# Ten of 25 tiles are picked by TensorE instead of nine, GpSimd multiplies six of the others, and fourteen tiles are summed from two parts

## What was changed

- `PICKED` goes from 9 to 10, so that GpSimd gathers 15 tiles a slot. Its landing waits come at tiles 5 and 12, and behind each of them it multiplies three gathered tiles with their features, from the sixth slot of a layer on. VectorE leaves these six tiles out.
- Fourteen tiles (6 to 19) are summed from two parts instead of seven (0 to 6). VectorE multiplies these first, into one buffer, and the other five tiles after the mask that makes the upper parts. ScalarE copies the upper parts to SBUF for TensorE and, in four rounds of 504 elements, to one PSUM buffer. VectorE subtracts each round from there, between its first picks of the next slot.
- ScalarE copies the rows in three pieces instead of one. Buffers are laid out anew, and the transposed sums move from bank 1 to bank 0.

```diff
@@ -14,23 +14,26 @@
 U8 = mybir.dt.uint8
 
 TILES = 25
-PICKED = 9
+PICKED = 10
 FETCHED = TILES - PICKED
 FOLD = 4
 FOLD_BITS = 2
 BANKS = 4
 SLOTS = 5
 PAIR = 2
-CUT = 7
+CUT = 14
+ROUNDS = 4
 QUAD = 4
-PARTS = (slice(0, 5), slice(5, 9))
+PARTS = (slice(0, 5), slice(5, 10))
 HALF = 5
 KEYS = 3
 TURNS = 3
-RESTS = (4, 12)
+RESTS = (5, 12)
+EARLY = 6
+LEAD = SLOTS
 WIN = 112
 NODE_P = 125
-ROOM = 3
+ROOM = 4
 SUB = 4
 EPS = 1e-5
 
...
@@ -86,15 +89,30 @@
         idx = [sb(f"idx{u}", [P, FETCHED], I32) for u in range(SLOTS)]
         ea = [sb(f"ea{u}", [P, TILES, F]) for u in range(SLOTS)]
 
-        xp = [sb(f"xp{i}", [P, TILES, D + FD]) for i in range(PAIR)]
+        WIDTH = D + FD
+        CUTS, WHOLES = CUT * WIDTH, (TILES - CUT) * WIDTH
+        ROUND = CUTS // ROUNDS
+        SPLIT = slice(EARLY, EARLY + CUT)
+        LATE = slice(EARLY + CUT, TILES)
+        EACH = EARLY // len(RESTS)
+        assert EARLY == EACH * len(RESTS) and all(EACH * (i + 1) <= r for i, r in enumerate(RESTS))
+        assert FETCHED <= SPLIT.stop <= FETCHED + PARTS[0].stop
+        assert CUTS % ROUNDS == 0 and ROUND <= 512
+        xbig = sb("xbig", [P, CUTS + PAIR * WHOLES])
+        xs = xbig[:, 0:CUTS].rearrange("p (a b) -> p a b", b=WIDTH)
+        xw = [xbig[:, CUTS + i * WHOLES:CUTS + (i + 1) * WHOLES].rearrange("p (a b) -> p a b", b=WIDTH)
+              for i in range(PAIR)]
+        x_far = xbig[:, 0:CUTS + WHOLES].rearrange("p (a b) -> p a b", b=WIDTH)
         hot = [sb(f"hot{i}", [P, TILES, WIN], F32R) for i in range(PAIR)]
 
 
-        cut_room = sb("cut_room", [P, ROOM, SUB * NODE_P])
-        xcut = cut_room[:].rearrange("p a b -> p (a b)")[:, 0:CUT * (D + FD)].rearrange("p (a b) -> p a b", b=D + FD)
-        xparts = sb("xparts", [P, CUT, 2, D + FD], F32R)
+        cut_room = sb("cut_room", [P, CUTS])
+        xcut = cut_room[:]
+        assert ROOM * SUB * NODE_P <= CUTS
+        xparts = sb("xparts", [P, 2, CUT, WIDTH], F32R)
...
@@ -192,7 +211,10 @@
         p_z = bank[0][0:WIN, 0:D + FD]
         p_agg = bank[2][0:D, 0:QUAD * WIN].rearrange("d (q w) -> d q w", w=WIN)
         p_parts = bank[0][0:WIN, 0:2 * (D + FD)]
-        p_zT, p_zxT = bank[1][:, 0:WIN], bank[1][0:D, WIN:2 * WIN]
+        Z_T = 2 * (D + FD)
+        assert Z_T + 2 * WIN <= 512
+        p_zT, p_zxT = bank[0][:, Z_T:Z_T + WIN], bank[0][0:D, Z_T + WIN:Z_T + 2 * WIN]
+        p_cut = bank[1][:, 0:ROUND]
         p_sel = [bank[3 + i][:, 0:SELW] for i in range(BANKS)]
         p_t = [bank[i][0:NODE_P, 0:SUB * D].rearrange("p (m d) -> p m d", d=D) for i in range(TURNS)]
         WIDE = TILES * F
...
@@ -296,6 +321,10 @@
 
             return layer * QUADS + g // QUAD
 
+        def early_to(layer, g):
+
+            return len(RESTS) * (layer * (G - LEAD) + max(0, g - LEAD + 1))
+
         def ends_quad(g):
 
             return g % QUAD == QUAD - 1 or g == G - 1
@@ -357,6 +386,9 @@
             def load_edges(layer, b, u):
 
                 sp.wait_ge(s_prod, layer * G + b * SLOTS + (u + 1))
+                early = early_to(layer, (b - 1) * SLOTS + u) if b else early_to(layer - 1, G - SLOTS + u) if layer else 0
+                if early:
+                    sp.wait_ge(s_early, early)
                 g = bass.ds(b * SLOTS + u, 1)
                 sp.dma_start(idx[u][:], src_f[g, :, :].rearrange("g p j -> (g p) j")).then_inc(s_idx[u], 16)
                 sp.dma_start(ea[u][:, cols_f, :], ea_f[g, :, :, :]
...
+
+                k = layer * G + b * SLOTS + u
+                here = slice(i * EACH, (i + 1) * EACH)
+                pool.wait_ge(s_seg, k + CREDIT - 1)
+                nc.gpsimd.tensor_tensor(
+                    xw[k % PAIR][:, here, D:D + FD].rearrange("p j (f d) -> p j f d", d=D),
+                    xg[u][:, here, :].unsqueeze(2).to_broadcast([P, EACH, F, D]),
+                    ea[u][:, here, :].unsqueeze(3).to_broadcast([P, EACH, F, D]), ALU.mult).then_inc(s_early, 1)
 
             def gather(layer):
 
@@ -440,6 +482,8 @@
                         for j in range(FETCHED):
                             if j in RESTS:
                                 pool.wait_ge(s_gath[u], (layer * BODIES + b) * (16 * FETCHED) + 16 * j)
+                                if b * SLOTS + u >= LEAD:
+                                    multiply_early(layer, b, u, RESTS.index(j))
                             pool.indirect_dma_start(
                                 out=xg[u][:, j, :], out_offset=None, in_=table[:, :],
                                 in_offset=bass.IndirectOffsetOnAxis(ap=idx[u][:, j:j + 1], axis=0),
...
@@ -585,8 +629,9 @@
                     rel.unsqueeze(2).to_broadcast([P, TILES, WIN]), ALU.is_equal)
 
             def products(buf, rows_of, features):
-                xj = rows_of.unsqueeze(2).to_broadcast([P, TILES, F, D])
-                ef = features.unsqueeze(3).to_broadcast([P, TILES, F, D])
+                tiles = buf.shape[1]
+                xj = rows_of.unsqueeze(2).to_broadcast([P, tiles, F, D])
+                ef = features.unsqueeze(3).to_broadcast([P, tiles, F, D])
                 return nc.vector.tensor_tensor(
                     buf[:, :, D:D + FD].rearrange("p j (f d) -> p j f d", d=D), xj, ef, ALU.mult)
 
...
@@ -623,7 +668,7 @@
                     fine[:, g * PICKED:(g + 1) * PICKED].unsqueeze(2).to_broadcast([P, PICKED, FINE]),
                     ALU.is_equal).then_inc(s_mask, 1)
 
-            def take_picks(layer, b, u, half):
+            def take_picks(layer, b, u, half, lower_of=None):
 
 
                 k = layer * G + b * SLOTS + u
@@ -636,36 +681,48 @@
                         spread[:, t - t0, :, :],
                         mask[k % PAIR][:, t, :].unsqueeze(1).to_broadcast([P, D, FINE]),
                         p_sel[t % BANKS].rearrange("p (d f) -> p d f", d=D), ALU.mult).then_inc(s_taken, 1)
+                    if lower_of is not None and t < ROUNDS:
+                        take_lower(lower_of, t)
                 dve.wait_ge(s_taken, k * PICKED + (t1 + PICKED))
                 nc.vector.tensor_reduce(xg[u % SLOTS][:, FETCHED + t0:FETCHED + t1, :],
                                         spread[:, 0:t1 - t0, :, :], AX_X, ALU.add).then_inc(s_xg, 1)
 
-            def multiply(layer, b, u):
+            def multiply_split(layer, b, u):
 
                 k = layer * G + b * SLOTS + u
                 body = layer * BODIES + b
                 dve.wait_ge(s_ea, k + 1)
                 dve.wait_ge(s_gath[u], body * (16 * FETCHED) + 16 * FETCHED)
-
+                dve.wait_ge(s_xg, k * 2 + 1)
+                if k:
+                    dve.wait_ge(s_lower, ROUNDS * k)
+                products(xs, xg[u][:, SPLIT, :], p_ea[k % PAIR][:, SPLIT, :]).then_inc(s_first_prod, 1)
+
+            def multiply_whole(layer, b, u):
+
+                k = layer * G + b * SLOTS + u
                 dve.wait_ge(s_xg, k * 2 + 2)
                 dve.wait_ge(s_seg, k + CREDIT - 1)
-                products(xp[k % PAIR], xg[u][:], p_ea[k % PAIR]).then_inc(s_prod, 1)
-
-            def cut_upper(layer, b, u):
-
-                k = layer * G + b * SLOTS + u
-                dve.wait_ge(s_xc, k + 1)
-                dve.wait_ge(s_prod, k + (1 + CREDIT))
-                nc.vector.tensor_scalar(xcut.bitcast(I32), xp[k % PAIR][:, 0:CUT, :].bitcast(I32), -(1 << 12), None,
+                if b * SLOTS + u < LEAD:
+                    products(xw[k % PAIR][:, 0:EARLY, :], xg[u][:, 0:EARLY, :], p_ea[k % PAIR][:, 0:EARLY, :])
+                products(xw[k % PAIR][:, EARLY:, :], xg[u][:, LATE, :], p_ea[k % PAIR][:, LATE, :]).then_inc(s_prod, 1)
+
+            def cut_upper(k):
+
+                dve.wait_ge(s_xc, 2 * k + 1)
+                dve.wait_ge(s_first_prod, k + 1)
+                if k:
+                    dve.wait_ge(s_upper, k)
+                nc.vector.tensor_scalar(xcut.bitcast(I32), xbig[:, 0:CUTS].bitcast(I32), -(1 << 12), None,
                                         ALU.bitwise_and).then_inc(s_cut, 1)
 
-            def take_lower(layer, b, u):
-
-                k = layer * G + b * SLOTS + u
-                dve.wait_ge(s_cut, k + 1)
+            def take_lower(k, r):
+
+                here = slice(r * ROUND, (r + 1) * ROUND)
+                lower = xparts[:, 1, :, :].rearrange("p a b -> p (a b)")
+                dve.wait_ge(s_round, ROUNDS * k + r + 1)
                 dve.wait_ge(s_seg, k + CREDIT)
-                nc.vector.tensor_tensor(xparts[:, :, 1, :], xp[k % PAIR][:, 0:CUT, :], xcut,
-                                        ALU.subtract).then_inc(s_lower, 1)
+                nc.vector.tensor_tensor(lower[:, here], xbig[:, here], p_cut, ALU.subtract).then_inc(s_lower, 1)
 
             def join(k):
 
@@ -701,17 +758,20 @@
                 for b, first, last in bodies(dve):
                     for u in range(SLOTS):
                         another = not (last and u == SLOTS - 1)
-                        multiply(layer, b, u)
+                        k = layer * G + b * SLOTS + u
```

(128 more changed lines are left out.)

## The computation

```python
def _nnconv(x, src, dst, edge_attr, ew, eb, rw, rb):
    W = (edge_attr @ ew + eb).reshape(edge_attr.shape[0], x.shape[1], rw.shape[1])
    xj = x[src]
    msg = jnp.einsum('ei,eio->eo', xj, W)
    agg = jax.ops.segment_sum(msg, dst, num_segments=x.shape[0])
    return agg + x @ rw + rb
h = jnp.maximum(_layernorm(x, axis=-1), 0.0)
for i in range(N_LAYERS - 1):
    h = _nnconv(h, src, dst, edge_attr, edge_w[i], edge_b[i], root_w[i], root_b[i])
    h = _batchnorm(h, bn_gamma[i], bn_beta[i])
    h = jax.nn.relu(h)
h = _nnconv(h, src, dst, edge_attr, edge_w[-1], edge_b[-1], root_w[-1], root_b[-1])
h = jax.nn.relu(h)
out = x + h @ pred_w + pred_b
```

## The kernel as it stood

| | before |
|---|---|
| time, median of 3 runs | 9035.02 us (9032.91 to 9041.84) |
| the profiled execution | 9038.23 us |
| its span | 9036.4 us |
| granted TensorE clock, mean | 0.928 |
| TensorE busy | 7972.3 us (88%) |
| VectorE busy | 6873.7 us (76%) |
| ScalarE busy | 5066.2 us (56%) |
| GpSimd busy | 5882.9 us (65%) |

### Profiler output for the unedited kernel

One profiled execution on the slowest core, in us unless ns is written; L12 is line 12 of the kernel. 1 busy time (PEld: TensorE's weight loads), 2 busy tenths in 40 slices (PEclk: granted clock), 3 DMA queues, 4 the chain that ended last, 5 costly groups with the idle time before them and its releaser, 6 DMA issues.

```text
span 9036.4 us, 121782 instructions
## 1 busy us (share of the span) xinstructions
PE 7972.3 (88%) x44926; PEld 7449.7 (82%) x44926; DVE 6873.7 (76%) x7407; ACT 5066.2 (56%) x8079; POOL 5882.9 (65%) x6010
## 2 busy tenths in 40 slices
PE   7988888888888898888888888889888988888987
PEld 5988888888888698888888888869888888888887
DVE  6877777777777787777777777778777777777775
ACT  5655555555555565555555555556555555555554
POOL 5666666666666466666666666646666666666664
PEclk8999999999999799999999999979999999999998
DMA  4111111111111111111111111111111111111110
GB/s 41 26 25 24 23 25 24 23 25 24 24 25 23 22 27 24 23 24 24 23 25 25 23 25 25 23 22 26 23 25 24 24 23 24 23 24 24 23 24 18
DMA packets 497074, 219.23 MB, mean 24 GB/s; under 512 B 303728, under 2 KB 447728, under 8 KB 496478
## 3 DMA queue, kind: packets, MB, share of 16 engines
q0 software_dynamic: 192000, 49.54, 7.5%
q1 hardware_dynamic: 271316, 159.98, 7.2%
q10 hardware_dynamic: 33162, 1.89, 0.4%
HBM read 207.43 MB, written 3.49 MB: 23 GB/s over the span
## 4 chain that ended last, share of the span: by engine, by line
POOL 59%; issue 25%; DMA 10%; PE 3%; DVE 1%; ACT 0%; POOLq 0%; DVEq 0%; ACTq 0%
POOL xg L443 59%; DMA xg<-node_table,idx 10%; PE bank L1038 1%; PE bank L1096 1%; PE bank L994 1%; PE bank L1108 0%; PE bank L981 0%; DMA xp<-in_src 0%; ACT agg L819 0%; POOLq L305 0%; DMA node_table<-rows 0%; PE bank L991 0%; DVE xp L590 0%; PE bank L1010 0%; PE bank L1011 0%
## 5 line engine op out<-in xcount | busy, mean ns | idle before, releaser
L443 POOL DMA_INDIRECT xg<-node_table,idx x6000 | 5882.1, 980 | 3074.4 <-issue 1644.9
L1038 PE MATMUL bank<-nodes,low_hot 128*128 128x400 f32 x27000 | 5465.0, 363 | 109.0 <-DVE spread L635 79.8
L1038 PEld LDWEIGHTS bank<-nodes,low_hot 128*128 128x128 f32 x27000 | 5226.2, 201 | 297.4 <-DVE spread L635 197.4
L590 DVE TENSOR_TENSOR xp<-xg,bank 128x3200 f32<-128x3200 f32 x375 | 1307.7, 3487 | 1428.5 <-DMA xg<-node_table,idx 1427.9
L877 ACT ACTIVATE distance<-key,low_id 128x640 bf16<-128x640 int16 (+1 forms) x3000 | 2074.9, 762 | 109.3 <-ACT low_hot L881 75.4
L881 ACT ACTIVATE low_hot<-distance,one 128x640 fp32r<-128x640 bf16 (+1 forms) x3000 | 2070.1, 761 | 0.0
L635 DVE TENSOR_TENSOR spread<-mask,bank 128x400 f32<-128x400 uint8 x3375 | 1719.9, 565 | 403.3 <-PE bank L1038 403.0
L994 PE MATMUL bank<-xp,hot 128*112 128x144 f32 x13500 | 1718.2, 286 | 0.0
L994 PEld LDWEIGHTS bank<-xp,hot 128*112 128x112 f32 x13500 | 1681.1, 177 | 0.0
L841 ACT ACTIVATE xparts<-cut_room 128x1008 fp32r<-128x1008 f32 x375 | 393.3, 1049 | 2108.3 <-DVE cut_room L659 2108.3
L640 DVE TENSOR_REDUCE xg<-spread 128x80 f32<-128x2000 f32 x750 | 1521.1, 2028 | 25.6
(11 more groups left out here) (104 smaller groups left out, 1595.0 us busy)
## 6 DMA issues: line engine op xcount, KB each, us to landing
key<-edge_keys SPq DMA_DIRECT2D x375, 288.0 KB
xg<-node_table,idx POOLq DMA_INDIRECT x6000
ea<-in_edge_attr SPq DMA_DIRECT2D x375, 64.0 KB
ea<-in_edge_attr SPq DMA_DIRECT2D x375, 36.0 KB
idx<-in_src SPq DMA_DIRECT2D x375, 8.0 KB
node_table<-rows SPq DMA_DIRECT2D x3, 781.2 KB
xp<-node_table SPq DMA_DIRECT2D x9, 192.0 KB
xp<-in_x SPq DMA_DIRECT2D x2, 781.2 KB
```

What stands on the lines that cost most here:

```text
L443: pool.indirect_dma_start(out=xg[u][:, j, :], out_offset=None, in_=table[:, :], in_offset=bass.IndirectOffsetOnAxis(ap=idx[u][:, j:j + 1], ...
L590: return nc.vector.tensor_tensor(buf[:, :, D:D + FD].rearrange("p j (f d) -> p j f d", d=D), xj, ef, ALU.mult)
L1038: last = nc.tensor.matmul(p_sel[t % BANKS], low_hot[:, f, t, :], nodes[i][:, f, :, :].rearrange("p d f -> p (d f)"), start=(f, i) == (0, 1 ...
```

## Forecast, written ahead of the run

The prediction took GpSimd's gathers to bound the kernel: its slot goes from 23.3 to 23.7 us, 360 slots cost 0.35 us more each, 126 us, and each layer's first five give back some 30. It forecast 9130 us, range 8860 to 9290.

## Timing with the edit

New time over old: 1.0366, so slower.

| | before | after |
|---|---|---|
| time, median | 9035.15 us (9030.32 to 9041.84, 8 runs) | 9365.92 us (9356.31 to 9372.12, 8 runs) |
| ratio, 95% interval | | 1.0366 (1.0355 to 1.0377) |
| span of the profiled execution | 9036.4 us | 9371.0 us |
| TensorE busy | 7972.3 us (88%) | 8252.0 us (88%) |
| VectorE busy | 6873.7 us (76%) | 7748.4 us (83%) |

The change made the kernel 331 us slower, 3.7%. The forecast was 95 us, and the time lies outside its range.

What follows compares the result with a forecast made beforehand.

Steps and rivals of the forecast that it cites:

- GpSimd's gathers set the time before: Kernel before: GpSimd's row of gathers bounds it at 23.3 us a slot; TensorE and VectorE wait for it.
- the first five slots of each layer give back some 30 us: Slots without multiplies at each layer's start: they return some 30 us of the 126 us added elsewhere.
- the 126 that it had for its 0.35 us a slot: The 360 slots with multiplies: each costs 0.35 us more on GpSimd, 126 us in all.
- A multiply of 384 elements on GpSimd takes 0.84 us: GpSimd's two multiplies a slot behind landing waits: 0.84 us each, middle of 0.42 to 1.26, so 1.7 a slot.
- The stall of gathers under VectorE's subtraction goes, the mask leaves 0.4 us: GpSimd's gathers: long ones under VectorE's subtraction vanish with PSUM reads; the doubled mask may hold one, 0.4 us a slot.
- GpSimd's new slot takes 23.7 us, 0.35 more: GpSimd's slot after the change: 15 gathers, 13 gaps, two landing waits, multiplies and 0.4 for the mask, 23.7 us.
- TensorE needs 21.4 us and VectorE 20.4 plus at most 1.5 of waits, both under GpSimd's slot: Other engines' work a slot: TensorE 21.4 us, VectorE 20.4 plus up to 1.5 waiting for ScalarE, both below GpSimd's slot.
- The strongest way to the other side was cheap multiplies, with 8700 us: GpSimd: multiplies take 0.42 us each and the mask hits no gather, slot 22.4 us, about 8700 us; faster overall 0.37.

## Afterwards

### Why the prediction was wrong

**Main cause.** The change raised two walls to nearly the same height, and each alone makes the kernel about 300 us slower. The first is the tenth pick in halves of five. Added alone to the kernel before, it gave 9330 us against 9031. Tile 9 of the picks needs the PSUM bank of tile 5, which VectorE, which reduces the picks in two halves, empties only after the first half's reduction, the mask, the subtraction and the one-hot comparison (7.2 us of work in that kernel); TensorE stood for 2.4 us in three slots of four and then ran the tile at a granted clock of 0.50, in one such slot 3.04 us instead of 1.5. With the same ten picks halved as six and four, so that tile 5 is emptied ahead of the reduction, that kernel took 8524 us, 806 less. The second wall is GpSimd's row of gathers, landing waits and multiplies, 23.9 us a slot, and a stall that comes with the multiplies: their output buffer is free only when the slot two before has been summed, so in the sixth slot of each layer GpSimd stands until TensorE has caught up, and the slots that it had gathered ahead are used up. In the changed kernel its six waits for these sums are 140.5 us in all, the longest 60.8; in the kernel before GpSimd stood for TensorE's sums for 9.2 us in all. With the picks of the changed kernel halved as six and four this wall alone was left (97.0 us of it the stalls), and the time was 9313 us. Taking both walls away (six and four, and no multiplies, waits and increments on GpSimd) gave 8653 us, 713 less than the changed kernel; six and four alone gave 53 less, and leaving out the multiplies alone, with their wait and increment kept, 66 less. An estimate of GpSimd's side from the traces: its slots took 0.54 us longer (mean from the eleventh on), some 200 us in 370 slots, and the stalls are 131 us more than six ordinary landing waits, together about the 331 us of the change. No run took the stall away alone. Nor was the rest of the change measured for itself (fourteen tiles summed from two parts, the four rounds through PSUM): with both walls gone the changed kernel took 128 us more than the kernel before with its ten picks halved as six and four, and its gathers took 0.988 us on average against 0.961.

**Step by step:**

- *GpSimd's gathers set the time before.* Right for most of each layer (23.2 to 23.3 us a slot), but not for its first six to 14 slots, which took about 19 us because their gathers were done ahead. The prediction took one length for all 375 slots. This is the first of its failed steps: what it compared with was too slow there by about 4 us a slot. The changed kernel takes 23 to 24 us in these slots too. Where the prediction had the first five slots of each layer give back some 30 us, the first ten slots of the three layers took 110 us longer; the other 212 us came behind them, against the 126 that it had for its 0.35 us a slot.
- *A multiply of 384 elements on GpSimd takes 0.84 us.* Right, 0.840 in 4000 to 5500 us, and in part luck: it was the middle of a bracket from 0.42 to 1.26. That GpSimd must wait for a free buffer ahead of a multiply was no term of the sum. The Trainium skill (GPSIMD Engine Reference, section 3.1) has GpSimd 1.96 times slower than VectorE on an add of two inputs. The trace agrees: VectorE took 3.49 us for 3200 elements, 1.09 ns each, GpSimd 2.19 ns each, twice that.
- *The stall of gathers under VectorE's subtraction goes, the mask leaves 0.4 us.* The first part is right: of the 299 gathers that started under a subtraction from PSUM none took over 1.00 us (mean 0.96). The second was set too low: the mean gather takes 0.992 us against the usual 0.944, 0.7 us a slot for 15. One gather took 1.40 us, started 0.07 us ahead of the 1.21 us mask and ended 0.12 us behind it. The Trainium skill (SBUF — State Buffer, "Who interferes with whom") says that `tensor_scalar` in a two-port mode and GpSimd's writing of gather descriptors exclude each other; the trace agrees: the 265 gathers that started under the mask took 1.65 us on average.
- *GpSimd's new slot takes 23.7 us, 0.35 more.* Nearly right: 23.9 us, 0.6 more than the 23.3 before. The mask's share was 0.3 us more than its 0.4, the landing waits with their multiplies 0.1 less.
- *TensorE needs 21.4 us and VectorE 20.4 plus at most 1.5 of waits, both under GpSimd's slot.* This step failed, and it hid the first wall. It added up each engine's work and never followed the banks. The work itself was nearly right: TensorE was busy 21.3 us a slot and VectorE 20.1 (from VectorE's 17.8 before, the prediction's own terms give 19.8, not its 20.4). TensorE, VectorE and ScalarE form a closed loop: from start to start, first reduction 2.2 us, one-hot comparison 3.0, first pick of the second half 0.6, tile 9 at half clock 3.1, key comparison 6.1, row copy, mask and copies of the upper parts 4.1, four rounds with their picks 5.2. It takes 24.2 us where tile 9 runs at a granted clock of 0.50 (1.2 GHz), and 22.9 at its shortest, where TensorE stands less and the tile runs at 2.4 GHz. With tile 5 emptied in the first half the same work took 21.1 us a slot where gathers were done ahead, close to the 21.4 that was summed for TensorE.
- *The strongest way to the other side was cheap multiplies, with 8700 us.* It named the wrong lever. Even without any multiply (their waits and increments kept) the changed kernel took 9300 us; what opens the way is the bank and GpSimd's row together, with 8653 us.

Half clock behind idle time is what the Trainium skill (TensorE: Matmul & The Clock Gate, "What's actually happening") describes: the lower clock is the default, and activity releases it. The traces agree: 0.50 granted right behind 2.4 and 3.6 us of idle time, and 1.00 over 1500 us in the kernel in which TensorE was 97% busy.

### What to carry to other kernels

Adding up each engine's work gives a slot's length only while no buffer closes a circle through several engines: for each buffer used in turn, write down which user the next one waits for, and what stands ahead of that in its engine's program. Here the same tenth tile cost 300 us or gained 485, by whether the first half had five tiles or six. A multiply put on the engine that gathers ahead brings its output buffer with it: count how many slots ahead that buffer lets the engine run. To see what the engines behind a prefetch can do, look at the first slots after it: 18.8 us there against 23.3 later told where the room was, and 23 to 24 us from the first slot on told that it was gone.

### What the runs showed of the hardware beyond what was expected

- On GpSimd, a wait on a semaphore that was nearly always passed already (in 4000 to 5500 us 126 waits ended with the landing, 11 with the segment sums), and an increment, behind a landing wait cost 0.56 us together (2.26 against 1.70 us until the next gather starts). A multiply of 0.84 us in place of the increment made it 2.5 (1.54 ahead of it, 0.84, and about 0.15 behind). So leaving out only the multiply saved 0.3 us each, a third of its length.
- The granted clock costs in steps. With ten picks alone nearly every slot took 22.8 or 24.3 us. Every fourth was the short one: TensorE also multiplies the transposed sums of four slots with the weights there, stands 0.5 us on average ahead of tile 9 instead of 2.4, and does the tile in 1.7 us; in the others it took 2.6 to 3.0 on average. In the changed kernel slots with the tile at 1.7 us took 23.5 on average, those with 3.0 took 24.3.
- How long a gather takes under VectorE depends on what VectorE does: gathers that started under the mask took 1.65 us on average (265 in the changed kernel), under a subtraction with both inputs in SBUF 1.40 (367 in the kernel before), under one with an input in PSUM 0.96 (299 in the changed kernel); the usual gather takes 0.94.
